# Other orders of work for five engines in a two-layer graph attention kernel, with three projection tiles split by GpSimd in place of two

## The edit

Only the lists change; no function does. The five steady orders, the fills and drains, and the PSUM banks of the pieces (`BANK`) are new. Three things can be counted in the steady orders:

- The raw copies are (0, 0), (0, 1) and (1, 3) in place of (1, 2) and (1, 3): q and k of layer 0 and the second k of layer 1 are split by POOL, the second q of layer 1 by ACT and DVE. POOL's list has 20 entries in place of 18 and DVE's 67 in place of 68.
- With projections, output products and transposes taken as one kind, scores as a second and pv as a third, one step of PE's order changes kind 15 times in place of 16: it goes into scores 6 times before and after, into the first kind 7 times before and 5 after, into pv 3 times before and 4 after.
- The oldest piece in a step is six steps back (the store of a result) in place of five, so the fill is one step longer.

```diff
 PE_ORDER = (
-    ("xt", -1), ("scores", 1, 0, -3), ("proj", 1, 5, -3), ("proj", 1, 3, -3), ("scores", 1, 1, -3),
-    ("proj", 0, 1, -1), ("pv", 1, 1, -4), ("pv", 0, 0, -2), ("pv", 0, 1, -2), ("pv", 1, 2, -4),
-    ("scores", 1, 2, -3), ("wo", 0, -2), ("proj", 0, 0, -1), ("proj", 1, 4, -3), ("scores", 1, 3, -3),
-    ("pv", 1, 3, -4), ("proj", 0, 2, -1), ("ht", -2), ("scores", 0, 0, -1), ("wo", 1, -4), ("scores", 0, 1, -1),
-    ("proj", 1, 1, -2), ("proj", 1, 0, -2), ("proj", 1, 2, -2), ("pv", 1, 0, -3),
+    ("xt", -1), ("wo", 0, -3), ("pv", 1, 3, -5), ("scores", 0, 0, -2), ("proj", 1, 5, -4), ("wo", 1, -5),
+    ("ht", -3), ("pv", 1, 0, -4), ("scores", 0, 1, -2), ("proj", 0, 0, -1), ("proj", 1, 1, -3), ("proj", 1, 0, -3),
+    ("proj", 1, 2, -3), ("proj", 1, 3, -3), ("scores", 1, 0, -3), ("pv", 0, 0, -2), ("pv", 1, 1, -4),
+    ("scores", 1, 1, -3), ("proj", 0, 1, -1), ("proj", 1, 4, -3), ("scores", 1, 2, -3), ("proj", 0, 2, -1),
+    ("pv", 0, 1, -2), ("pv", 1, 2, -4), ("scores", 1, 3, -3),
 )
...
 POOL_ORDER = (
-    ("proj_hi", 1, 2, -3), ("proj_lo", 1, 2, -3), ("v3", 0, 2, -2), ("mask", 1, -2), ("proj_hi", 1, 3, -3),
-    ("proj_lo", 1, 3, -3), ("x1", -3), ("rstd", 1, -5), ("bias", 1, -4), ("mask", 0, -1), ("out", -5),
-    ("rstd", 0, -2), ("h", -2), ("bias", 0, -1), ("diag", -2), ("h_hi", -2), ("h_lo", -2), ("v2", 0, 2, -1),
+    ("rstd", 0, -3), ("h", -3), ("h_hi", -3), ("h_lo", -3), ("mask", 0, -1), ("proj_hi", 0, 0, -1),
+    ("v2", 0, 2, -2), ("bias", 0, -2), ("v3", 0, 2, -2), ("x1", -3), ("mask", 1, -2), ("proj_hi", 1, 3, -3),
+    ("proj_lo", 1, 3, -3), ("proj_lo", 0, 0, -1), ("rstd", 1, -5), ("out", -5), ("proj_hi", 0, 1, -1), ("diag", -2),
+    ("proj_lo", 0, 1, -1), ("bias", 1, -3),
 )
...
-BANK = (0, 3, 1, 0, 3, 2, 1, 0, 1, 2, 1, 3, 0, 2, 3, 2, 3, 1, 2)
+BANK = (0, 2, 1, 2, 1, 3, 2, 3, 0, 1, 3, 2, 0, 1, 2, 3, 1, 2, 3)
 E_BANK = (1, 0, 1, 0, 1, 0, 1, 0, 1, 0, 1, 0)
...
 POOL_FILL = (
-    ("mask", 0, 0), ("mask", 1, 0), ("bias", 0, 0), ("diag", 0), ("split", 0, 0), ("v2", 0, 2, 0), ("split", 1, 0),
+    ("mask", 0, 0), ("mask", 1, 0), ("proj_hi", 0, 0, 0), ("proj_lo", 0, 0, 0), ("proj_hi", 0, 1, 0),
+    ("proj_lo", 0, 1, 0), ("split", 0, 0), ("split", 1, 0), ("bias", 0, 0), ("mask", 0, 1), ("proj_hi", 0, 0, 1),
...
```

More of the change, by code:

```diff
@@ L38 @@
[L38 to L42, removed]
@@ L46 @@
+    ("exp", 1, 1, 1, -3),
 )
 DVE_ORDER = (
[L49 to L52, removed]
@@ new lines @@
+    ("scale", 1, 1, 1, -4), ("recip", 1, 2, 0, -4), ("stats", 0, -3), ("ot_lo", 1, 2, -5), ("aggr", 0, -3),
+    ("ot_lo", 1, 3, -5), ("scale", 1, 2, 0, -4), ("p2", 1, 1, 1, -4), ("max", 0, 0, 0, -2), ("p2", 1, 2, 0, -4),
+    ("proj_lo", 1, 5, -4), ("recip", 0, 0, 0, -2), ("scale", 0, 0, 0, -2), ("max", 0, 0, 1, -2),
+    ("recip", 1, 2, 1, -4), ("xt_lo", -1), ("scale", 1, 2, 1, -4), ("p2", 0, 0, 0, -2), ("y", 1, -5),
+    ("max", 0, 1, 0, -2), ("recip", 0, 0, 1, -2), ("scale", 0, 0, 1, -2), ("ot_lo", 1, 0, -4), ("p2", 1, 2, 1, -4),
@@ new lines @@
+    ("p2", 0, 0, 1, -2), ("max", 0, 1, 1, -2), ("stats", 1, -5), ("recip", 0, 1, 0, -2), ("scale", 0, 1, 0, -2),
+    ("proj_lo", 1, 1, -3), ("recip", 1, 3, 0, -4), ("scale", 1, 3, 0, -4), ("p2", 0, 1, 0, -2),
+    ("proj_lo", 1, 0, -3), ("p2", 1, 3, 0, -4), ("recip", 1, 3, 1, -4), ("aggr", 1, -5), ("scale", 1, 3, 1, -4),
+    ("max", 1, 0, 0, -3), ("max", 1, 0, 1, -3), ("recip", 0, 1, 1, -2), ("scale", 0, 1, 1, -2), ("p2", 1, 3, 1, -4),
+    ("proj_lo", 1, 2, -3), ("p2", 0, 1, 1, -2), ("recip", 1, 0, 0, -3), ("max", 1, 1, 0, -3),
@@ new lines @@
+    ("xt", 0), ("proj", 0, 0, 0), ("proj", 0, 1, 0), ("proj", 0, 2, 0), ("xt", 1), ("bound", 0),
+    ("scores", 0, 0, 0), ("proj", 0, 1, 1), ("proj", 0, 0, 1), ("scores", 0, 1, 0), ("proj", 0, 2, 1),
+    ("scores", 0, 0, 1), ("pv", 0, 0, 0), ("pv", 0, 1, 0), ("xt", 2), ("wo", 0, 0), ("ht", 0), ("scores", 0, 1, 1),
+    ("proj", 0, 0, 2), ("proj", 1, 1, 0), ("proj", 1, 0, 0), ("proj", 1, 3, 0), ("scores", 1, 0, 0),
+    ("proj", 1, 2, 0), ("scores", 1, 1, 0), ("pv", 0, 0, 1), ("proj", 0, 1, 2), ("scores", 1, 2, 0),
@@ new lines @@
+    ("pv", 0, 1, 1), ("proj", 1, 4, 0), ("scores", 1, 3, 0), ("wo", 0, 1), ("proj", 0, 2, 2), ("scores", 0, 0, 2),
+    ("proj", 1, 5, 0), ("xt", 3), ("ht", 1), ("scores", 0, 1, 2), ("pv", 1, 0, 0), ("proj", 0, 0, 3),
+    ("proj", 1, 1, 1), ("proj", 1, 0, 1), ("proj", 1, 2, 1), ("proj", 1, 3, 1), ("scores", 1, 0, 1),
+    ("pv", 1, 1, 0), ("proj", 0, 1, 3), ("scores", 1, 1, 1), ("pv", 0, 0, 2), ("proj", 1, 4, 1),
+    ("scores", 1, 2, 1), ("proj", 0, 2, 3), ("pv", 0, 1, 2), ("scores", 1, 3, 1), ("xt", 4), ("wo", 0, 2),
@@ new lines @@
+    ("pv", 1, 2, 0), ("pv", 1, 3, 0), ("proj", 1, 5, 1), ("scores", 0, 0, 3), ("scores", 0, 1, 3), ("ht", 2),
+    ("wo", 1, 0), ("proj", 0, 0, 4), ("proj", 1, 1, 2), ("proj", 1, 0, 2), ("proj", 1, 2, 2), ("pv", 1, 0, 1),
+    ("pv", 1, 1, 1), ("pv", 0, 0, 3), ("scores", 1, 0, 2), ("proj", 1, 3, 2), ("proj", 1, 4, 2),
+    ("scores", 1, 1, 2), ("proj", 0, 1, 4), ("proj", 0, 2, 4), ("scores", 1, 2, 2), ("xt", 5), ("pv", 0, 1, 3),
+    ("scores", 1, 3, 2), ("wo", 0, 3), ("pv", 1, 2, 1), ("pv", 1, 3, 1), ("scores", 0, 0, 4), ("proj", 1, 5, 2),
@@ L100 @@
+    ("scores", 0, 1, 4), ("ht", 3), ("wo", 1, 1), ("pv", 1, 0, 2), ("proj", 0, 0, 5), ("proj", 1, 0, 3),
+    ("proj", 1, 1, 3), ("proj", 1, 2, 3), ("proj", 1, 3, 3), ("scores", 1, 0, 3), ("pv", 1, 1, 2),
+    ("proj", 1, 4, 3), ("scores", 1, 1, 3), ("proj", 0, 1, 5), ("proj", 0, 2, 5), ("scores", 1, 2, 3),
+    ("pv", 0, 0, 4), ("pv", 0, 1, 4), ("pv", 1, 2, 2), ("scores", 1, 3, 3),
 )
 PE_DRAIN = (
-    ("xt", -2), ("scores", 1, 0, -4), ("proj", 1, 5, -4), ("proj", 1, 3, -4), ("scores", 1, 1, -4),
[3 rows of a table removed]
@@ L107 @@
[L107 to L116, removed]
@@ L117 @@
-    ("proj", 1, 4, -1), ("scores", 1, 3, -1), ("pv", 1, 3, -2), ("pv", 1, 0, -1), ("wo", 1, -2), ("pv", 1, 1, -1),
+    ("xt", -2), ("wo", 0, -4), ("pv", 1, 3, -6), ("scores", 0, 0, -3), ("proj", 1, 5, -5), ("wo", 1, -6),
+    ("ht", -4), ("scores", 0, 1, -3), ("pv", 1, 0, -5), ("proj", 0, 0, -2), ("proj", 1, 0, -4), ("proj", 1, 1, -4),
+    ("proj", 1, 2, -4), ("proj", 1, 3, -4), ("scores", 1, 0, -4), ("pv", 1, 1, -5), ("proj", 0, 1, -2),
+    ("scores", 1, 1, -4), ("proj", 1, 4, -4), ("scores", 1, 2, -4), ("proj", 0, 2, -2), ("pv", 0, 0, -3),
@@ new lines @@
+    ("pv", 1, 2, -5), ("scores", 1, 3, -4), ("pv", 0, 1, -3), ("pv", 1, 3, -5), ("scores", 0, 0, -2), ("wo", 0, -3),
+    ("xt", -1), ("proj", 1, 5, -4), ("wo", 1, -5), ("ht", -3), ("scores", 0, 1, -2), ("pv", 1, 0, -4),
+    ("proj", 0, 0, -1), ("proj", 1, 1, -3), ("proj", 1, 0, -3), ("proj", 1, 3, -3), ("proj", 1, 2, -3),
+    ("scores", 1, 0, -3), ("proj", 0, 1, -1), ("pv", 1, 1, -4), ("pv", 0, 0, -2), ("scores", 1, 1, -3),
+    ("proj", 1, 4, -3), ("pv", 0, 1, -2), ("scores", 1, 2, -3), ("proj", 0, 2, -1), ("wo", 0, -2),
@@ new lines @@
+    ("scores", 1, 3, -3), ("pv", 1, 2, -4), ("proj", 1, 5, -3), ("scores", 0, 0, -1), ("pv", 1, 3, -4), ("ht", -2),
+    ("scores", 0, 1, -1), ("wo", 1, -4), ("pv", 1, 0, -3), ("proj", 1, 0, -2), ("proj", 1, 2, -2),
+    ("proj", 1, 1, -2), ("pv", 1, 1, -3), ("proj", 1, 4, -2), ("scores", 1, 0, -2), ("proj", 1, 3, -2),
+    ("pv", 0, 0, -1), ("scores", 1, 1, -2), ("pv", 1, 2, -3), ("pv", 0, 1, -1), ("wo", 0, -1), ("scores", 1, 2, -2),
+    ("pv", 1, 3, -3), ("proj", 1, 5, -2), ("scores", 1, 3, -2), ("pv", 1, 0, -2), ("ht", -1), ("wo", 1, -3),
@@ L118 @@
+    ("proj", 1, 1, -1), ("proj", 1, 0, -1), ("proj", 1, 2, -1), ("scores", 1, 0, -1), ("proj", 1, 3, -1),
+    ("scores", 1, 1, -1), ("pv", 1, 1, -2), ("proj", 1, 4, -1), ("scores", 1, 2, -1), ("pv", 1, 2, -2),
+    ("pv", 1, 3, -2), ("scores", 1, 3, -1), ("proj", 1, 5, -1), ("wo", 1, -2), ("pv", 1, 0, -1), ("pv", 1, 1, -1),
     ("pv", 1, 2, -1), ("pv", 1, 3, -1), ("wo", 1, -1),
@@ new lines @@
+    ("proj_hi", 0, 2, 0), ("xt_hi", 1), ("exp", 0, 0, 0, 0), ("p1", 0, 0, 0, 0), ("exp", 0, 0, 1, 0),
+    ("raw", 0, 0, 1), ("p1", 0, 0, 1, 0), ("exp", 0, 1, 0, 0), ("exp", 0, 1, 1, 0), ("p1", 0, 1, 0, 0),
+    ("raw", 0, 1, 1), ("p1", 0, 1, 1, 0), ("ot_hi", 0, 0, 0), ("exp", 0, 0, 0, 1), ("ot_hi", 0, 1, 0),
+    ("p1", 0, 0, 0, 1), ("proj_hi", 0, 2, 1), ("xt_hi", 2), ("exp", 0, 0, 1, 1), ("ht_f", 0), ("p1", 0, 0, 1, 1),
+    ("exp", 0, 1, 0, 1), ("raw", 0, 0, 2), ("exp", 0, 1, 1, 1), ("proj_hi", 1, 1, 0), ("p1", 0, 1, 0, 1),
@@ new lines @@
+    ("proj_hi", 1, 0, 0), ("raw", 1, 3, 0), ("p1", 0, 1, 1, 1), ("exp", 1, 0, 0, 0), ("proj_hi", 1, 2, 0),
+    ("exp", 1, 0, 1, 0), ("p1", 1, 0, 0, 0), ("ot_hi", 0, 0, 1), ("p1", 1, 0, 1, 0), ("raw", 0, 1, 2),
+    ("exp", 1, 1, 0, 0), ("exp", 1, 1, 1, 0), ("ot_hi", 0, 1, 1), ("p1", 1, 1, 0, 0), ("proj_hi", 1, 4, 0),
+    ("exp", 1, 2, 0, 0), ("p1", 1, 1, 1, 0), ("p1", 1, 2, 0, 0), ("proj_hi", 0, 2, 2), ("exp", 0, 0, 0, 2),
+    ("proj_hi", 1, 5, 0), ("xt_hi", 3), ("p1", 0, 0, 0, 2), ("ht_f", 1), ("exp", 1, 2, 1, 0), ("ot_hi", 1, 0, 0),
@@ new lines @@
```

(60 more changed lines are left out.)

409 lines of the change are left out of this document (176 added, 233 removed), and 3 rows, old and new, of the table PE_DRAIN.

## What the kernel has to compute

```python
# layer 0: 4 heads of 64                      # layer 1: 8 heads of 64
q, k, v = x @ Wq, x @ Wk, x @ Wv              h = layernorm(x) * gamma + beta
sim = q @ k.T * 64 ** -0.5                    q, k, v = split(h @ w_qkv.T)
sim = where(adj, sim, -max)                   sim = where(adj | eye, q @ k.T * 64 ** -0.5, -1e9)
out = softmax(sim) @ v                        out = softmax(sim) @ v
x = layernorm(x + out @ Wo + bo)              x = layernorm(x + out @ w_out.T + b_out)
```

## The kernel as it stood

| what | value |
|---|---|
| time, median of 3 | 1016.03 us (1014.68 to 1018.45) |
| the profiled execution | 1014.14 us, span 1012.4 us |
| PE busy | 974.8 us, 96% |
| DVE busy | 962.3 us, 95% |
| ACT busy | 925.5 us, 91% |
| POOL busy | 593.7 us, 59% |
| PE's share of the chain that ended last | 82% |
| PE busy in 0 to 60, 60 to 100, 100 to 900, 900 to 1013 us | 47.19, 37.79, 797.20, 92.65 us |
| PE matmuls in 100 to 900 us, and in all | 7996, 9622 |
| start of the last L621 matmul ahead of a pv piece, and of the piece | 501.17, 501.38 us |
| start of the last L621 matmul ahead of a transpose (L710), and of the transpose | 513.78, 513.91 us |
| one POOL cast of a copied q or k tile | 616 ns (q), 612 ns (k) |
| one ACT copy of a projection to SBUF | 621 ns |

### One profiled run, no edit

One profiled execution on the slowest core, in us unless ns is written; L12 is line 12 of the kernel. 1 busy time (PEld: TensorE's weight loads), 2 busy tenths in 40 slices (PEclk: granted clock), 3 DMA queues, 4 the chain that ended last, 5 costly groups with the idle time before them and its releaser, 6 DMA issues.

```text
span 1012.4 us, 31048 instructions
## 1 busy us (share of the span) xinstructions
PE 974.8 (96%) x9622; PEld 868.2 (86%) x9622; DVE 962.3 (95%) x3859; ACT 925.5 (91%) x2884; POOL 593.7 (59%) x914
## 2 busy tenths in 40 slices
...
GB/s 192 79 70 102 160 108 126 124 124 125 144 121 125 121 122 129 134 140 110 132 123 125 121 150 110 131 122 126 126 134 131 114 128 129 119 119 126 119 103 94
DMA packets 435619, 124.99 MB, mean 123 GB/s; under 512 B 416512, under 2 KB 434688, under 8 KB 435456
## 3 DMA queue, kind: packets, MB, share of 16 engines
...
...
## 4 chain that ended last, share of the span: by engine, by line
PE 82%; DVE 11%; ACT 3%; issue 3%; DMA 0%; POOL 0%; POOLq 0%; DVEq 0%; ACTq 0%; SPq 0%
PE bank L619 19%; PE bank L620 15%; PE bank L621 15%; PE bank L634 15%; PE bank L658 15%; DVE probs L917 3%; DVE planes L939 3%; PE bank L710 3%; ACT bank L789 1%; ACT planes L800 1%; DVE ot_lo L946 1%; DVE x_in L955 1%; DVE bn L962 0%; PE bank L726 0%; DVE rsums L925 0%
## 5 line engine op out<-in xcount | busy, mean ns | idle before, releaser
L789 ACT ACTIVATE bank<-probs,negmax 128x256 f32<-128x256 f32 x768 | 369.9, 488 | 13.5 <-DVE negmax L917 6.4
L800 ACT ACTIVATE planes<-bank,scales 128x256 f16<-128x256 f32 x768 | 320.4, 478 | 31.4 <-DVE scales L932 30.3
L939 DVE SCALAR_TENSOR_TENSOR planes<-bank,scales,planes 128x256 f16<-128x256 f32 x768 | 331.1, 477 | 5.7 <-ACT planes L800 2.8
L917 DVE CUSTOM_DVE_ANT_0 probs<-bank,mask 128x256 f32<-128x256 f32 x768 | 289.0, 417 | 3.8 <-PE bank L634 2.7
L658 PE MATMUL bank<-turned,v 128*64 128x256 f16 x2816 | 177.4, 276 | 11.0 <-issue 6.2
L658 PEld LDWEIGHTS bank<-turned,v 128*64 128x64 f16 (+1 forms) x2816 | 146.5, 110 | 29.0 <-issue 16.0
L789 ACT ACTIVATION_READ_ACCUMULATOR bank<-probs,negmax 128x1 f32 x768 | 159.6, 208 | 0.0
L634 PE MATMUL bank<-k_hi,q_hi 64*128 64x256 f32 x768 | 128.4, 329 | 7.5 <-DVE negmax L917 5.8
L619 PE MATMUL bank<-xt_hi,w_hi_k 128*128 128x256 f32 x384 | 115.3, 300 | 3.1 <-DVE xt_lo L886 2.2
L619 PE MATMUL bank<-w_hi_o,ot_hi 128*128 128x256 f32 x384 | 115.3, 300 | 2.2 <-DVE ot_lo L946 1.9
L634 PEld LDWEIGHTS bank<-k_hi,q_hi 64*128 64x128 f32 x768 | 73.0, 184 | 45.2 <-issue 31.3
...
## 6 DMA issues: line engine op xcount, KB each, us to landing
...
```

Source lines behind the costliest of these rows:

```text
L789: e = nc.scalar.activation(e_bank(layer, pair, hh)[:, ic * NODES:(ic + 1) * NODES], probs[layer][pair % 2][:, hh, ic, :], ACT.Exp, bias=ne ...
L800: a = nc.scalar.activation(planes[layer][pair % 2][:, hh, ic, 0, :], e_bank(layer, pair, hh)[:, ic * NODES:(ic + 1) * NODES], ACT.Copy, sc ...
L917: m = nc.vector.tensor_tensor_reduce(out=probs[layer][pair % 2][:, hh, ic, :], in0=s_ps[hh][:, ic * NODES:(ic + 1) * NODES], in1=mask[laye ...
L939: o = nc.vector.scalar_tensor_tensor(planes[layer][i][:, hh, ic, 1, :], e_bank(layer, pair, hh)[:, ic * NODES:(ic + 1) * NODES], scales[la ...
```

## Measured

Slower: a run takes 1.7% more time than it did.

| | before | changed |
|---|---|---|
| median of 6 runs | 1015.36 us (1014.59 to 1018.45) | 1033.7 us (1030.38 to 1036.14) |
| ratio | 1 | 1.0172, 95% interval 1.0147 to 1.0197 |
| the profiled execution, its span | 1014.14, 1012.4 us | 1036.14, 1034.4 us |
| PE busy / POOL busy | 974.8 / 593.7 us | 975.6 / 650.7 us |
| 1500th to 8700th PE matmul | 720.9 us | 733.2 us |

The kernel got slower by 18.3 us. The last two rows of the table count PE's matmul records in order of time: the 7,200 of the middle are the same amount of work in both kernels. Of the 22.0 us between the two profiled executions 12.3 lie there, 6.1 ahead and 3.6 behind.

A forecast was written before the change was run, and what follows sets the result against it. The prediction took TensorE (PE) to bound the steady steps; 1016 us less 8 for changes of kind plus 3 for the ends gave about 1011 us. It expected 1010.8 us, 8 times in 10 within 1003.5 to 1017.5.

The forecast's parts named there:

- PE bounds the steady steps, so its own time in a step counts first: Steady steps: TensorE busy 199.94 of 200 us, so PE's own time counts first, then the program's two ends.
- the sum: Whole program: 1016 us, less 8 for fewer changes of kind, plus 3 for the ends, about 1011 us.
- A change of kind costs about 0.19 us, the new order saves 0.29 us in a step, 8 us in all: PE's steady order: into scores-to-output-product kind 0.19 us, into pv 0.09; 9 us in 32 steps or 6, taken as 8.
- The third tile on POOL gives DVE slack and saves nothing by itself: Steady steps: DVE loses a 0.68 us subtraction, POOL gains 0.62 and 1.29 us; no direct saving, PE being busy.
- The first scores start 3 us later, which with the weight splits costs 3 us at the ends: Fill: first q and k both pass POOL, 1.9 us each, weight splits pushed back; 3 us charged for the ends.
- the drain, which was said to gain little: End of the program: the prediction claimed only a little gain there, within the 3 us charged for both ends.
- The strongest way to a slower kernel: q and k of layer 0 reach PE late, 0.5 us a step, 1024 us: Steady steps: these tiles come late through POOL, PE waits 16 us in all; slower had chance 0.14.

## Afterwards

### Why the prediction was wrong

The kernel got slower because PE stood still for longer, with as much work as before. Of the 22.0 us between the two profiled executions 12.3 lie in the steady middle and 9.7 at the two ends. The main cause is a new wait of PE in the steady steps: in the changed orders the pv piece of layer 0's second pair comes up before the DMA transpose of its second head has landed. Between 100 and 900 us PE stood still for it 10.3 us in 17 steps, 1.7 us in 5 before. With that transpose issued one place earlier in the DMA queue, and nothing else changed, the wait was 1.7 us, and the 7,200 matmuls in the middle of the program took 722.6 us, where the changed kernel had taken 733.2 and the one before 720.9: 10.6 of the 12.3 us lost there came back. The other way round, in the kernel before, the same exchange gave 1158.6 us; there the entry that went ahead also had an open wait, so that run shows the direction and not the size.

It is not the whole slowdown. The median fell from 1033.7 to 1028.7 us with this edit, 5.0 of the 18.3 us, against 8.8 us between the two profiled executions. What is left lies mostly at the two ends of the program.

- *PE bounds the steady steps, so its own time in a step counts first.* True of the kernel before: 199.94 us busy of 200. It was carried over to the changed kernel without looking at what each piece waits for there, and the sum had no term for waits in the steady steps. This is the step that failed. The mean step grew from 29.99 to 30.52 us: at the pace of its matmuls it got shorter by 0.25 us, and what it lost beyond that pace rose from 0.17 to 0.95 us. The trace of the kernel before could have warned of it: the pv piece started a median of 0.25 us after its transpose had landed, only 0.16 us more than the signal takes. A new order has to be checked against such margins, that of the DMA queue too.
- *A change of kind costs about 0.19 us, the new order saves 0.29 us in a step, 8 us in all.* This held. The starts stand 0.21 and 0.22 us apart, then 0.12. For each pair of neighbouring pieces, take the shortest distance between their last matmuls that either kernel shows for such a pair: the steady order adds up to 29.82 us before and 29.57 in the changed kernel, 0.25 us less, or 8 us in 32 steps. But no step ran at that pace: the shortest whole step was 29.89 us before and 29.96 after. The Trainium skill, page "TensorEngine Tiling (Array Packing)", section Key Properties, says that a change of the tiling mode drains TensorE; the gaps of 0.21 us in place of 0.12 us at each change between 64-row and 128-row weights agree with it.
- *The third tile on POOL gives DVE slack and saves nothing by itself.* Right in its pieces: the subtraction took 0.68 us on DVE and 1.3 us on POOL, POOL's busy time rose by 57 us, and PE did not wait for POOL's q or k in the steady steps. With layer 0's q and k given back to ACT and DVE the kernel took 1047.5 us, 13.8 us more, with DVE at 197.3 of 200 us. That POOL has room was too simple: PE now waits in each step for POOL's split of h, about 0.15 us, where it had 1.66 us to spare before.
- *The first scores start 3 us later, which with the weight splits costs 3 us at the ends.* They started 1.65 us later (14.46 against 12.81 us). This term was too small: the ends together cost 9.7 us, 6.1 up to the 1500th matmul and 3.6 behind the 8700th. The mechanism shows in part. PE's 300th matmul started 4.2 us later than in the kernel before, and only 1.4 us later with layer 0's q and k given back to ACT and DVE. The rest is in the lists. The first transpose of h now stands in PE's list directly behind the output product it depends on. PE's last matmul of that product started at 37.02 us and the transpose at 42.38, while residual, statistics, the root and h were worked out one after another; in the kernel before, PE had an x transpose, scores and a projection to do in the same place. In the drain, which was said to gain little, two pv pieces of the last graphs wait up to 3.7 us for a transpose, 2.0 us before. No run isolated the ends: this part is read from the traces.
- *The strongest way to a slower kernel: q and k of layer 0 reach PE late, 0.5 us a step, 1024 us.* The mean step did grow by 0.53 us, but for other waits, not for these tiles, so the nearness of the size is luck. The sum also left out its own 3 us for the ends: with them this way leads to 1027 us.

Not all of the steady loss is that one transpose: beyond their pace the scores waited 4.0 us for DVE's maxima, 0.4 before. Putting these maxima first in DVE's list removed such waits and brought more elsewhere, 1035.9 us in all. With the transpose ahead the changed kernel is still 1.2% slower than the one before: its ends cost 11.5 us, and its steady stretch of 722.6 us is no shorter than 720.9. The 0.25 us a step that the fewer changes of kind save went into waits in every run.
